# First half of the last scores in the projection banks, row of scales behind the last value product, first projection fed operand by operand

**Profile.** How to read it: one execution, slowest core, us unless ns; L and a number is a source line. 1 busy time by engine, 2 the same in 40 slices (tenths; PEclk the granted TensorE clock), 3 DMA queues, 4 the chain that set the end, 5 groups by cost and what they waited for, 6 DMA issues and landing times.

```text
span 334.5 us, 5856 instructions
## 1 busy us (share of the span) xinstructions
PE 315.4 (94%) x2326; PEld 265.3 (79%) x2328; DVE 257.8 (77%) x404; ACT 198.4 (59%) x283; POOL 28.6 (9%) x48
## 2 busy tenths in 40 slices
PE   8999999999999999889999877997999999999994
PEld 8878778777777777678887666786899999999993
DVE  2699844754554757566799999688999999999983
ACT  4736532334335535930619696449688978888871
POOL 1200000000002000933001200220000000000000
PEclk9999999999999999999999999999999999999999
DMA  6999311300004200244964689183899899999000
GB/s 189 407 383 281 113 58 31 128 0 2 1 2 127 94 2 2 72 152 143 405 228 149 257 324 374 49 289 129 280 375 384 326 388 365 318 368 376 20 0 31
DMA packets 17547, 63.75 MB, mean 191 GB/s; under 512 B 2128, under 2 KB 2256, under 8 KB 15600
## 3 DMA queue, kind: packets, MB, share of 16 engines
q1 hardware_dynamic: 16832, 61.02, 50.3%
q0 software_dynamic: 688, 2.36, 2.4%
HBM read 63.11 MB, written 0.26 MB: 189 GB/s over the span
## 4 chain that ended last, share of the span: by engine, by line
PE 66%; DVE 20%; ACT 5%; issue 4%; DMA 2%; SPq 2%; DVEq 0%; ACTq 0%
PE proj L1188 9%; PE proj L1190 9%; PE proj L1189 9%; PE pvp L1628 6%; DVE hl L741 5%; PE tps L1320 4%; PE sps L1310 3%; PE sps L1188 3%; PE sps L1190 3%; PE sps L1189 3%; PE pvp L1632 3%; DMA raw<-in_wv 2%; ACT hl L447 2%; PE pvp L1333 2%; PE tps L1619 1%
## 5 line engine op out<-in xcount | busy, mean ns | idle before, releaser
L447 ACT ACTIVATE hl<-raw 128x2048 fp32r<-128x2048 f32 (+3 forms) x39 | 55.9, 1432 | 22.7 <-PE proj L1190 11.5
L447 ACT ACTIVATE hl<-area 128x1408 fp32r<-128x1408 f32 (+2 forms) x39 | 52.3, 1370 | 4.7 <-PE tps L1190 4.7
L1188 PE MATMUL proj<-hl 128*128 128x512 f32 x128 | 52.2, 408 | 0.6 <-DVE keys_b L823 0.5
L1190 PE MATMUL proj<-hl 128*128 128x512 f32 x128 | 50.0, 391 | 0.0
L1189 PE MATMUL proj<-hl 128*128 128x512 f32 x128 | 50.0, 391 | 0.0
L1080 DVE TENSOR_TENSOR hl<-area,hl 128x1408 fp32r<-128x1408 f32 x26 | 42.0, 1615 | 1.3 <-ACT hl L447 1.3
L741 DVE TENSOR_TENSOR hl<-raw,hl 128x2048 fp32r<-128x2048 f32 (+1 forms) x17 | 35.6, 2095 | 2.2 <-ACT hl L447 2.1
L1188 PEld LDWEIGHTS proj<-hl 128*128 128x128 f32 x128 | 24.1, 188 | 7.0 <-DVE keys_b L823 1.7
L1190 PEld LDWEIGHTS proj<-hl 128*128 128x128 f32 x128 | 24.0, 188 | 5.3
L1189 PEld LDWEIGHTS proj<-hl 128*128 128x128 f32 x128 | 24.1, 188 | 4.4
L1188 PE MATMUL sps<-hl,yTh 128*128 128x352 f32 (+1 forms) x76 | 26.6, 350 | 1.0 <-DVE hl L1080 1.0
(11 more groups left out here) (261 smaller groups left out, 669.0 us busy)
## 6 DMA issues: line engine op xcount, KB each, us to landing
area<-in_w1r SPq DMA_DIRECT2D x12, 704.0 KB, 6.3
area<-in_w3r SPq DMA_DIRECT2D x12, 704.0 KB, 7.4
area<-in_w2r SPq DMA_DIRECT2D x7, 768.0 KB, 5.2
raw<-in_wom SPq DMA_DIRECT2D x4, 1024.0 KB, 4.9
raw<-in_ctx SPq DMA_DIRECT2D x3, 1024.0 KB, 14.8
raw<-in_wqu SPq DMA_DIRECT2D x4, 768.0 KB, 4.3
raw<-in_w2r SPq DMA_DIRECT2D x4, 768.0 KB, 5.8
raw<-in_w1r SPq DMA_DIRECT2D x4, 704.0 KB, 6.5
```

The costliest lines, as they stand in the source:

```text
L447: return nc.scalar.activation(o, i, ACT.Copy)
L1188: nc.tensor.matmul(o, w[0], m[0], start=start, stop=False)
L1190: return nc.tensor.matmul(o, w[0], m[1], start=False, stop=stop)
```

**Timings so far.**

- time, median of 3 (lowest to highest): 336.6 us (336.3 to 336.97)
- the profiled execution's own time: 336.19 us
- its span in the profile: 334.5 us
- busy share PE, DVE, ACT, POOL: 94%, 77%, 59%, 9%
- mean granted clock of TensorE: 0.999
- chain that ended last, by engine: PE 66%, DVE 20%, ACT 5%, issue 4%, DMA 2%, SPq 2%

**Task.**

```python
def _w8a8_linear(x, w, b):
    qx, sx = _dyn_quant(x)
    qw, sw = _quant_weight(w)
    y = jnp.einsum('bnc,oc->bno', qx, qw) * (sx * sw[:, 0])
    return y + b
...
q = _w8a8_linear(x, wq, bq).reshape(B, N, H, D).transpose(0, 2, 1, 3)
k = (cond @ wk.T + bk).reshape(B, L, H, D).transpose(0, 2, 1, 3)
v = (cond @ wv.T + bv).reshape(B, L, H, D).transpose(0, 2, 1, 3)
scores = jnp.einsum('bhnd,bhld->bhnl', q, k) * inv_sqrt_d + mask[:, None]
attn = jax.nn.softmax(scores, axis=-1)
o = jnp.einsum('bhnl,bhld->bhnd', attn, v)
o = o.transpose(0, 2, 1, 3).reshape(B, N, C)
return _w8a8_linear(o, wo, bo)
...
x = x + _L0_xattn_ref(_layernorm(x, axis=-1), ctx_2048, mask, ...)
x = x + _L0_attn_ref(_layernorm(x, axis=-1), ...)
x = x + _L0_ffn_ref(_layernorm(x, axis=-1), ...)
```

**Patch.** The first half of scores 7 is written to the two projection banks, and the calls around it are reordered on three engines. The second half waits for the reduction of scores 6 alone. `hi(7)` and `hi(8)` on ScalarE move ahead by one place each. `row_of_scales(1)` and the products behind it go behind the last value product; its copy on VectorE goes behind the quantisation. The first projection takes each operand as it is split: high x high on the high halves, then low x high, then high x low. Its warm-up has 14 products instead of 22, and `k_low(0)` stands ahead of the layer norm's statistics.

```diff
--- before.py
+++ after.py
@@ -162,6 +162,11 @@
         tps = [ctx.enter_context(nc.psum_tensor(f"tps{i}", [P, 512], F32)) for i in range(2)]
         pvp = ctx.enter_context(nc.psum_tensor("pvp", [P, 512], F32))
         misc = ctx.enter_context(nc.psum_tensor("misc", [P, 512], F32))
+
+        def sbank(i, c):
+            if (i, c) == (7, 0):
+                return [proj[0][:, :], proj[1][:, :]]
+            return [sps[:, 0:CH], sps[:, CH:2 * CH]]
 
         def tbank(w):
             return proj if w >= 13 and w % 2 else tps
@@ -569,14 +574,14 @@
             ot_evac(4)
 
             pt_evac(10)
+            hi(7)
             k_hi(31)
             pt_evac(11)
-            hi(7)
+            hi(8)
             exp_pair(12)
             exp_pair(13)
             ot_evac(5)
             pt_evac(12)
-            hi(8)
             pt_evac(13)
             exp_pair(14)
             exp_pair(15)
@@ -823,10 +828,10 @@
                 nc.vector.scalar_tensor_tensor(k_hl[1][g][:, t], proj[n % 2][:, :], bkT[:, g:g + 1], k_hl[0][g][:, t],
                                                ALU.add, ALU.subtract).then_inc(k_lo, 1)
 
+            k_low(0)
             v.wait_ge(x_in, 16)
             link(nc.vector.bn_stats(st[:, 0:6], x[:, :]))
             nc.vector.bn_aggr(mv[:, :], st[:, 0:6]).then_inc(stats, 1)
-            k_low(0)
             normalise(0)
             k_low(1)
             lo(2)
@@ -877,7 +882,7 @@
                     if c == 0 and last_user[w] is not None:
                         v.wait_ge(t_mm, 2 * (last_user[w] + 1))
                     first, both = nmax[:, 16 + w:17 + w], nmax[:, w:w + 1]
-                    nc.vector.tensor_tensor_reduce(pbuf[w][:, CH * c:CH * (c + 1)], sps[:, CH * h2:CH * (h2 + 1)],
+                    nc.vector.tensor_tensor_reduce(pbuf[w][:, CH * c:CH * (c + 1)], sbank(i, c)[h2],
                                                    mask[:, CH * c:CH * (c + 1)], -1.0, first if c else 3e38, ALU.add, ALU.min,
                                                    accum_out=both if c else first).then_inc(s_red, 1)
 
@@ -954,8 +959,8 @@
             reduce_half(6, 1)
 
             reduce_half(7, 0)
+            reduce_half(7, 1)
             pt_evac(12)
-            reduce_half(7, 1)
             pt_evac(13)
             pt_evac(14)
             pt_evac(15)
@@ -965,13 +970,13 @@
             v.wait_ge(o_done, 2)
             link(nc.vector.tensor_reduce(small[:, 54:55], ob[:, 0:cut], AX.X, ALU.max, apply_absolute_value=True))
             link(nc.vector.tensor_scalar(small[:, 54:55], small[:, 54:55], QEPS * QMAX, None, ALU.max))
-            take_row(1)
             attend_out(1, NPAIR - 2, NPAIR)
             v.wait_ge(o_done, 3)
             link(nc.vector.tensor_reduce(small[:, 55:56], ob[:, cut:D], AX.X, ALU.max, apply_absolute_value=True))
             link(nc.vector.tensor_scalar(small[:, 34:35], small[:, 55:56], small[:, 54:55], 1.0 / QMAX, ALU.max, ALU.mult))
             link(nc.vector.reciprocal(small[:, 35:36], small[:, 34:35]))
             quantise_rows(ob[:, :], 1)
+            take_row(1)
             xqT_copy(1)
             dequantise(1)
             v.wait_ge(x_bias, 1)
@@ -1217,6 +1222,17 @@
                     else:
                         pe.wait_ge(v_out, v_before[m])
 
+            def first_products(k, w, m):
+
+                o = proj[0][:, :]
+                nc.tensor.matmul(o, w[0], m[0], start=k == 0, stop=False)
+                pe.wait_ge(lo_first, 1)
+                nc.tensor.matmul(o, w[1], m[0], start=False, stop=False)
+                pe.wait_ge(*piece_at(1 + k, lo_first, lo_done))
+                last = nc.tensor.matmul(o, w[0], m[1], start=False, stop=k == KT - 1)
+                if k == KT - 1:
+                    last.then_inc(proj_mm, 1)
+
             def part(n):
                 kind, c, j = parts[n]
                 slot = where[CTX_Q[c]]
@@ -1229,15 +1245,19 @@
                     pe.wait_ge(*piece_at(KT + j, lo_first, lo_done))
                 for k in range(KT):
                     if n == 0:
-                        pe.wait_ge(*piece_at(1 + k, lo_first, lo_done))
+                        pe.wait_ge(*piece_at(1 + k, hi_first, hi_done))
                     if kind == "K":
                         w = split(wk_hl, lambda t: t[:, j * D + k * P:j * D + (k + 1) * P])
                         m = split(slot, lambda t: ktile(t, k, 0, CH, CH))
                     else:
                         w = split(slot, lambda t: ktile(t, k, P * j, P * (j + 1), CH))
                         m = split(wv_hl, lambda t: ktile(t, k, 0, D, D))
+                    if n == 0:
+                        first_products(k, w, m)
+                        continue
                     last = mm3(proj[n % 2][:, :], w, m, k == 0, k == KT - 1)
-                last.then_inc(proj_mm, 1)
+                if n:
+                    last.then_inc(proj_mm, 1)
 
             def keep_warm(bank, n):
 
@@ -1269,7 +1289,7 @@
                 nc.tensor.matmul((misc[:, :], sps[:, 0:512])[n], ones[:, :], dg[:, :, :].rearrange("p t n -> p (t n)"), start=True, stop=True).then_inc(sw_mm, 1)
 
             def integer_product(w, n):
-                pe.wait_ge(sw_row, n + 1)
+                pe.wait_ge(sw_row, 1)
                 pe.wait_ge(xqT_ready, n + 1)
                 pe.wait_ge(wT_ready, 2 * (n + 1))
                 for k in range(KT):
@@ -1277,7 +1297,7 @@
                 last.then_inc(q_mm, 1)
 
             pe.wait_ge(consts, 4)
-            keep_warm(pvp, 22)
+            keep_warm(pvp, 14)
             for n in range(0, 8):
                 part(n)
             pe.wait_ge(consts, 6)
@@ -1301,18 +1321,23 @@
             def scores(i, c):
                 b, g = i // 4, i % 4
                 n = 2 * i + c
-                if n:
-                    pe.wait_ge(s_red, 2 * n)
+                if n == 14:
+                    pe.wait_ge(k_lo, 16)
+                elif n:
+                    pe.wait_ge(s_red, 28 if n == 15 else 2 * n)
                 t = slice(CH * c, CH * (c + 1))
+                o = sbank(i, c)
                 for j, (wi, mi) in enumerate(((0, 0), (1, 0), (0, 1))):
                     for h2 in range(2):
                         rr = slice(64 * h2, 64 * (h2 + 1))
-                        last = nc.tensor.matmul(sps[:, CH * h2:CH * (h2 + 1)], q_hl[wi][rr, B * g + b, :], k_hl[mi][g][rr, t],
+                        last = nc.tensor.matmul(o[h2], q_hl[wi][rr, B * g + b, :], k_hl[mi][g][rr, t],
                                                 start=j == 0, stop=j == 2)
                 last.then_inc(s_mm, 1)
 
             def p_transposes(w):
                 pe.wait_ge(e_done, w + 1)
+                if w == 13:
+                    pe.wait_ge(s_red, 30)
                 for c in range(2):
                     if w:
                         pe.wait_ge((pt_a, pt_d)[c], w - 1 if w >= 13 else w)
@@ -1409,24 +1434,21 @@
             part(31)
             p_transposes(11)
             scores(6, 1)
+            scores(7, 0)
             values(5)
 
-            pe.wait_ge(k_lo, 16)
-            scores(7, 0)
+            scores(7, 1)
             p_transposes(12)
             back(5)
-            scores(7, 1)
             p_transposes(13)
             values(6)
             p_transposes(14)
             back(6)
+            p_transposes(15)
+            values(7)
             pe.wait_ge(s_red, 32)
             row_of_scales(1)
-            p_transposes(15)
-            values(7)
-            keep_warm(proj[1], 3)
             back(7)
-            pe.wait_ge(sw_row, 2)
             keep_warm(proj[1], 12)
             x_transposes(1)
             keep_warm(proj[1], 3)
```

**Outcome.** New time over old: 0.9916, so faster.

The kernel after the change takes 333.88 us (333.69 to 334.3) against 336.45 us (336.15 to 336.97) of the kernel before on the same chip: a ratio of 0.9916, with an interval of 0.9893 to 0.9939. That is 2.6 us less. The profiled execution took 334.07 us and its span is 332.3 us. One execution of the kernel before, on the chip of the last two experiments, was in a slow state (357.78 us, mean granted clock 0.849) and counts in no ratio.

The account below looks back on a forecast made before the run. The prediction took a chain of waits between VectorE and in-order TensorE to bound the kernel. About 1.5 and 0.9 us made 2.4 us, so 336.6 - 2.4 = 334.2 us; it predicted 334.3 us, between 333.6 and 335.6 us.

Parts of the forecast that it names:

- The start counts for nothing: First projections: the first begins about 1 us earlier, but the fourth stays at 17.38 us; counted as 0.
- VectorE's idle time, 1.5 us: Attention's tail: VectorE's waits of 1.15 and 0.46 us for scores 7; value product 6's evacuation moves forward about 1.5 us.
- ScalarE keeps up because a weight copy moves: Attention's tail: one weight copy of 1.93 us goes into ScalarE's idle 2.73 us ahead of the last key half.
- the two of the sum: Attention's tail: about 1.5 us from the value product's evacuation and about 0.9 us from the row of scales, making 2.4 us.
- The row of scales, 0.9 us: Ahead of the last transposes: the 1.02 us row, about 0.9 not overlapped, moves behind the last value product and hides there.
- The gain carries to the end: After the attention's tail: VectorE and TensorE waits, with no transfer, carry the 2.4 us through to the end.
- The rival, a clock that falls for want of warm-up: First projections: a TensorE pause halves the clock, fourth about 3.7 us later, 337.9 us; chance of slower 0.08.

Follow-up runs that it names:

- the last two experiments: The changed kernel with the row of scales and its copy put back, 334.62 us; the changed kernel with ScalarE's two weight copies put back, 335.05 us.

**Why the prediction was right.**

**The main cause.** Two moves in the tail of the cross-attention shorten its path by 2.8 us, and that is the gain. The first half of scores 7 no longer waits for the bank of scores 6: with scores 7 put back in that bank, and the calls around them in their old order, 1.62 us of the 2.80 us were lost and the kernel took 335.62 us. The row of scales no longer stands ahead of the last transposes, nor its copy ahead of the last warm-up: with these alone put back, 1.20 us were lost. The gain of the bank also needs a weight copy out of ScalarE's way: with the copies put back, 1.05 us were lost. These losses are read as distances in the traces, from the start of the second low key half to the centred row that ends the cross-attention, 137.61 us before and 134.81 us after. The changed tail without the new start took 334.22 us, against 336.88 us of the kernel before on the same chip. Executions of the two at the same mean clock, 0.995, have medians of 334.24 and 336.89 us.

**The start counts for nothing: right.** The forecast was that the first projection begins 1 us earlier and that the fourth still waits for value weights that land at 13.97 us. The first projection began at 7.21 instead of 8.42 us, its last product at 10.12 instead of 11.04 us (0.9 us earlier, where 0.7 was forecast), the second at 10.75 instead of 11.27 us, and the fourth at 17.25 instead of 17.38 us, where the weights had landed 0.13 us sooner. With the changed start alone the kernel took 336.46 us against 336.88 us, and executions at the same granted clock 336.65 against 336.71 us; from the low half of the second keys to the end of the cross-attention it took 137.52 us, against 137.61 us before.

**VectorE's idle time, 1.5 us: right.** The forecast read this gain from two waits of VectorE for scores 7, 1.15 and 0.46 us. After the change they were 0 and 0.17 us, value product 6 came 1.7 us earlier (1.6 us by its distance from the second low key half), and with scores 7 back in their old bank and order it was lost again. The first half of scores 7 is written from 132.77 us while VectorE reads the bank of scores 6 from 133.19 us. The Trainium skill, in "PSUM — Partial Sum Buffer", section "Summary: rules for kernel authors", says that what is read while a matmul runs should lie in a different bank, or at least in a different quadrant. The trace agrees as far as it goes: from 133.19 us TensorE writes the projection banks and VectorE reads the scores' bank, and neither waits for the other.

**ScalarE keeps up because a weight copy moves: right, and more than a side condition.** The copy of 1.91 us ran at 128.39 us, inside a wait that shrank from 2.73 to 0.91 us. The forecast gave the copy no price. With both copies put back in their old places and all else changed, ScalarE's evacuation ended 0.7 us behind VectorE's, the last two exponentials ran 1.3 us later counted from the second low key half, and 1.05 us of the gain were lost. So this is no third term beside the two of the sum: the new bank is worth its 1.62 us only with the copy out of the way.

**The row of scales, 0.9 us: the term that was mis-sized.** The matmuls that spread the weights' scales over the partitions take 1.02 us, and the forecast put the gain of moving them behind the last value product at 0.9 us. It measured 1.20 us. The forecast took only the matmul's own time out of the space ahead of the last transposes, and against the kernel with the row put back those did start 0.85 us earlier (1.08 us by the clock of the traces, of which 0.23 us is a later start of the keys there). The rest came behind the last value product: the warm-up products ahead of the quantised transposes had waited for the copy of the row, and now start 0.11 us behind the last output transpose, where with the row put back it was 0.55 us. The row itself costs 0.19 us more there than the three warm-up products that it replaces, so 0.25 us remain of that; 0.10 us more come with the products themselves, 2.68 instead of 2.78 us to the next transposes. The sum was 2.4 us; in the tail it measured 2.8 us. That the time moved by 2.57 us, nearer to the forecast than the tail did, is in part luck: the row was priced 0.3 us too low, and 0.2 us of the tail's gain do not show in the medians. Where these are lost is not known.

**The gain carries to the end: right for the time, not for the two profiles.** The time moved by 2.6 us, but the two profiled spans by 2.2 us. In the latent attention TensorE pauses 2.01 us and again 0.59 us, in both kernels. Behind these pauses the granted clock was 0.53 over 3.6 us in the profile of after, so for most of it at 1.2 GHz, and 1.00 in the profile of before, at 2.4 GHz. That cost 0.77 us between the two. This is no effect of the change: in one comparison 7 of 10 executions of the kernel before had a mean granted clock of 0.994 or 0.995 and took 336.54 to 336.97 us, and 3 had 0.999 or 1.0 and took 335.89 to 336.04 us; in another, all 15 had 0.995 or less. All four executions of the kernel after had 0.994 or 0.995. With the longer pause filled by seven products on ones, the mean clock was 0.998 or more in all four executions and the changed kernel took 333.56 us, 0.66 us less than the changed tail alone on the same chip. The Trainium skill, in "TensorE: Matmul & The Clock Gate", section "What's actually happening", says that the monitor's window runs free of the kernel, so that the point where the clock changes moves. The traces agree: in one the matmuls slow down with the transposes between the two pauses, in another only with the fourth product behind them.

**The rival, a clock that falls for want of warm-up: it did not come about.** It would have put the fourth projection 3.7 us later. With 14 products instead of 22, TensorE did pause 0.67 us ahead of the first projection, and the granted clock stayed at 1.00 there:

```profile
5.30:7.20 1.90, 1.25 (x12) 1.06 (x10) 0.70 (x2) 1.21 (x2) 0.00 (x0) 1.00 0.98 345
7.20:10.75 3.55, 3.30 (x12) 2.00 (x13) 3.55 (x6) 3.31 (x6) 0.00 (x0) 1.00 1.09 407
```

The row alone would not prove it, for it reads 1.00 from the start, where the matmuls on ones come at 7 in a microsecond up to 5.36 us and at 11 in the next 1.18 us. The pace of the products does: those of the first projection start 0.23 us apart from 8.27 us on, as in the kernel before, and not 0.43 us apart as in the clock drop.

**What to carry to other kernels.**

Where an engine shows short waits for a product, ask first whether the product waited only for a bank: a bank that another stage has just given up can save that wait, here 1.6 us together with the order of the calls that it allows. Then ask what else stands in that space on the other engines, for a copy of 1.9 us in the wrong place would have kept 1.05 us of the gain back. And before the gain is read off two profiles, compare the granted clock of the same stretch in both: one of the two had a drop worth 0.77 us that the kernel before has in some executions too.

**What the runs showed of the hardware that was not expected.**

The same matmuls behind the same pauses (2.01 us and 0.59 us, four transposes between them) ran at a granted clock of 1.00 in one execution and 0.53 in another of nearly the same program: twelve products of 512 columns took 2.84 us in one and 4.41 us in the other. With the first pause cut to 0.25 us the mean clock was 0.998 or more in each of four executions.

What the drop costs depends on where it begins. In the kernel after it began with the third product behind the pauses and cost 0.77 us of the path. In the kernel with the changed tail alone it began with the transposes between them, in part where TensorE would have waited anyway, and cost 0.29 us. Over one set of executions of the kernel before it is worth about 0.8 us: the medians are 336.79 us with it and 335.94 us without.

At the start of the trace the granted clock reads 1.00 while the first matmuls on ones run at a slower pace, 7 in a microsecond up to 5.36 us and then 11 in 1.18 us. Whether TensorE runs at its full pace there is read from the matmuls and not from that row.
